# One megakernel of linear attention, cross-attention and a routed mixture: batch closing spread over two steps, attention norm folded into the output weights, weight pieces at other steps, mixture begun a step earlier

### Which function is being tuned?

```python
# 1: linear attention, 16 heads of 16; q and k are softmaxed apart
q, k, v = x @ Wq.T + bq, x @ Wk.T + bk, x @ Wv.T + bv       # split into heads
q = softmax(q, axis=-1)                                     # over a head's 16 channels
k = softmax(k, axis=-2)                                     # over the 1024 tokens of the batch
state = einsum('bhnd,bhne->bhde', k, v)
out = einsum('bhnd,bhde->bhne', q, state)
out = (out - mean(out)) * rsqrt(var(out) + 1e-5) * ln_g + ln_b
x = layernorm(x + out @ Wo.T + bo)
# 2: cross-attention, 8 heads of 32, on 77 context rows, with a mask
x = layernorm(x + softmax(x K^T * 32**-0.5 + b + mask) V)
# 3: mixture, 8 experts, 4 of them per token, 256 -> 1024 -> 256
w, idx = top_k(softmax(x @ router_w), 4); w = w / sum(w)
x = layernorm(x + sum_j w_j * (gelu(x @ up_w[idx_j]) @ down_w[idx_j]))
```

### What does the change do?

- PIECE_STEPS are other steps; the last is 35 where it was 36. With it MIX0 becomes 37, so 12 steps are mixed.
- The closing is split. In the step before it (`ending`) PE turns the key maximum, VectorE makes the diagonal, PE spreads it, and VectorE takes the maximum off K at the end of its step. In the closing step ScalarE takes the exponentials ahead of its other late work, PE makes the state after the context logits and ahead of the context values, and VectorE builds it before the value shares.
- Z isn't normed. Its mean is taken off by the weights: each row's mean over the inputs is subtracted from woT once, in step 1, and the reciprocal deviation is a factor in `first_sum`, one step later. z_ready is gone.
- The mask's product opens the sum of the context logits, ahead of the wait for x1T.
- The last weight piece is staged in place of wqkv and XA and no longer in place of V; the scratch of the early tables lies in eqp and cmpab; early_slots runs in step COUNT_STEP + 1.
- Outside the mixture GpSimd takes deviation 1 ahead of deviation 0.

```diff
@@ -70,7 +70,7 @@
 
 
 
-PIECE_STEPS = [2, 3, 4, 5, 6, 7, 8, 9, 12, 15, 18, 21, 24, 28, 32, 36]
+PIECE_STEPS = [2, 3, 4, 5, 7, 9, 11, 12, 13, 16, 18, 21, 23, 27, 30, 35]
 HALF_STEPS = [TB + 4 + HT * (half + 1) for half in range(HALVES)]
 STEPS = (TB + 1) * (B - 1) + HALF_STEPS[1] + 2
 
@@ -80,7 +80,7 @@
 COUNT_STEP = HALF_STEPS[1] + (TB + 1) * (EARLY_BATCHES - 1) + 2
 MIX0 = PIECE_STEPS[-1] + 2
 assert EARLY <= (TOPK * N * EARLY_BATCHES - EXP * (SLOTS - 1) + SLOTS - 1) // SLOTS
-assert MIX0 - 2 > COUNT_STEP and MIX0 - 2 > (TB + 1) * (B - 1) + TB
+assert MIX0 - 2 > COUNT_STEP + 1 and MIX0 - 2 >= (TB + 1) * (B - 1) + TB
 GROUPS_PER_STEP = HC // GRP
 MIXED = STEPS - MIX0
 assert MIXED < EARLY
@@ -103,7 +103,12 @@
 def closing(s):
 
     b, i = divmod(s, TB + 1)
-    return b if b < B and i == TB else None
+    return b if 0 <= b < B and i == TB else None
+
+
+def ending(s):
+
+    return closing(s + 1)
 
 
 def square_piece(s):
@@ -149,6 +154,7 @@
     use(tr, "x", 0)
     for half in range(CC):
         use(sm, "cv", half)
+    use(sm, "wm")
     for s in range(STEPS):
         a, after = first_tile(s), first_tile(s + 1)
         c0, c1, c2, c3, c4 = (chain_tile(s, d) for d in range(5))
@@ -162,8 +168,6 @@
             use(tr, "q", c0)
         if a is not None:
             use(big, "qkv", a)
-        if closing(s) is not None:
-            use(sm, "km", closing(s))
         if c2 is not None:
             use(tr, "x1", c2)
         if after is not None:
@@ -181,18 +185,20 @@
         if c3 is not None:
             use(tr, "pa", c3)
             use(tr, "pb", c3)
-        if closing(s) is not None:
-            use(sm, "kb", closing(s))
+        if ending(s) is not None:
+            use(sm, "km", ending(s))
         if c2 is not None:
             use(big, "lg", c2)
+        if closing(s) is not None:
+            for c in range(CC):
+                use(sm, "st", closing(s), c)
         if c3 is not None:
             use(sm, "pv", c3)
         if s < MIX0 and c4 is not None:
             use(tr, "x2", c4)
             use(sm, "rt", c4)
-        if closing(s) is not None:
-            for c in range(CC):
-                use(sm, "st", closing(s), c)
+        if ending(s) is not None:
+            use(sm, "kb", ending(s))
         for half in range(HALVES):
             b, i = divmod(s - HALF_STEPS[half], TB + 1)
             if i == 1 and 0 <= b < B:
...
@@ -371,8 +378,9 @@
         L = sb("L", [P, TB, EXP])
         lm = sb("lm", [P, TB])
         le = sb("le", [P, TB, EXP])
-        cmpa = sb("cmpa", [P, HT, EXP, EXP], BF16)
-        cmpb = sb("cmpb", [P, HT, EXP, EXP], BF16)
+        cmpab = sb("cmpab", [P, HT * EXP * EXP])
+        cmpa, cmpb = (cmpab[:, i * (HT * EXP * EXP // 2):(i + 1) * (HT * EXP * EXP // 2)].bitcast(BF16).rearrange("p (t a b) -> p t a b", t=HT, a=EXP)
+                      for i in range(2))
         eqp = sb("eqp", [P, 2, HT, TOPK, EXP])
         eqs, prods = eqp[:, 0], eqp[:, 1]
         lower = sb("lower", [P, EXP, EXP], BF16)
...
@@ -417,8 +426,15 @@
             assert carved[0] <= spare[0].shape[1]
             return at.rearrange("p (a b) -> p a b", b=shape[1]) if len(shape) == 2 else at
 
+        EK = EARLY_BATCHES * N // SLOTS
+        carved, spare = [0], [eqp[:, :, :, :, :].rearrange("p a t j e -> p (a t j e)")]
+        tiles1, start1, first1 = carve(EXP), carve(EXP), carve(EXP)
+        end1, steps1 = carve(EXP), carve(EK)
+        scaled1 = carve(EARLY, EXP)
+        carved[0], spare[0] = 0, cmpab[:, :]
+        past1, cmp1 = carve(EARLY, EXP + 1), carve(EXP, EK)
         LATE = ETILES - EARLY
-        carved, spare = [0], [Q[:, :, :].rearrange("p t c -> p (t c)")]
+        carved[0], spare[0] = 0, Q[:, :, :].rearrange("p t c -> p (t c)")
         cmpt, tiles, endt, start, first = carve(EXP, PER), carve(EXP), carve(EXP), carve(EXP), carve(EXP)
         steps, blocks, endb, startb = carve(PER), carve(EXP), carve(EXP), carve(EXP)
         past, hot, scaled = carve(LATE, EXP + 1), carve(LATE, EXP), carve(LATE, EXP)
...
@@ -479,7 +495,7 @@
 
             if n < 2 * EXP - 1:
                 return k["wd"][:, EXP - 1 - (n % 2 if n < 2 * EXP - 4 else 0)].rearrange("p s c h -> p (s c h)").bitcast(F32)
-            return V[:, :, :, :].rearrange("p t c m -> p (t c m)")[:, 0:CC * HID]
+            return load_place[:, :]
 
         places.close()
 
@@ -489,9 +505,9 @@
         xg = place("xg", [P, 2, SB, ROW // 2])
         xgT = place("xgT", [P, 2, 2 * CC, SLOTS], F16)
         h = place("h", [P, H_RING, GRP * SLOTS])
+        y = place("y", [P, 2, SB, C])
         rec = place("rec", [P, RING, SB, REC], I32)
         place("rest_of_rec", [P, RING, SB, 16 - REC], I32)
-        y = place("y", [P, 2, SB, C])
         hh = place("hh", [P, HALF_RING, GRP * SLOTS], F16)
         hl = place("hl", [P, HALF_RING, GRP * SLOTS], F16)
         place("rest_of_V", [P, TB * CC * (P + 1) - 2 * HALF_RING * GRP * SLOTS // 2])
...
@@ -588,7 +598,7 @@
                     sp.wait_ge(zeros_stored, 16 * 2 * SB)
                     sp.wait_ge(slots_cleared, 16 * (EXP * CAP // (P * INIT_SLOTS)))
                 elif n == 2 * EXP - 1:
-                    sp.wait_ge(sm_ready, SM["st", B - 1, CC - 1] + 1)
+                    sp.wait_ge(big_ready, BIG["qkv", NT - 1] + 1)
                     sp.wait_ge(w_split, n)
                 elif n >= 2:
                     sp.wait_ge(w_split, n - 1 if n < 2 * EXP - 4 else n)
@@ -816,12 +826,14 @@
                     inverse_deviation(2, c4)
                 if s >= MIX0:
                     gather(s - MIX0 + 2)
-                if c0 is not None:
+                if s >= MIX0 and c0 is not None:
                     inverse_deviation(0, c0)
                 if s == 4:
                     pool.wait_ge(slots_cleared, 16 * (EXP * CAP // (P * INIT_SLOTS)))
                 if c1 is not None:
                     inverse_deviation(1, c1)
+                if s < MIX0 and c0 is not None:
+                    inverse_deviation(0, c0)
                 if s == MIX0 - 1:
                     gather(0)
                     gather(1)
...
@@ -938,6 +950,12 @@
                     copy_turned(x1T, "x1", c2, XD ** -0.5)
                 if after is not None:
                     copy_turned(xT, "x", after)
+                b = closing(s)
+                if b is not None:
+                    for q in range(KG):
+                        act.wait_ge(ks_ready, KG * b + q + 1)
+                        at = slice(q * TB // KG, (q + 1) * TB // KG)
+                        act.activation(K[:, at, :], K[:, at, :], ACT.Exp).then_inc(ke_ready, 1)
                 for half in range(HALVES):
                     b, i = divmod(s - HALF_STEPS[half] - 1, TB + 1)
                     if i == 0 and 0 <= b < B:
@@ -950,12 +968,6 @@
                 if c3 is not None:
                     copy_probs("pa", c3)
                     copy_probs("pb", c3)
-                b = closing(s)
-                if b is not None:
-                    for q in range(KG):
-                        act.wait_ge(ks_ready, KG * b + q + 1)
-                        at = slice(q * TB // KG, (q + 1) * TB // KG)
-                        act.activation(K[:, at, :], K[:, at, :], ACT.Exp).then_inc(ke_ready, 1)
                 if c4 is not None:
                     high_rows(c4)
                     copy_turned(x2T, "x2", c4)
@@ -1022,6 +1034,13 @@
 
             for c in range(CC):
                 dve.tensor_scalar(woT[:, c, :], woT[:, c, :], gb[:, 0, c:c + 1], None, ALU.mult).then_inc(woT_ready, 1)
+
+            def centre_weights():
+                dve.wait_ge(woT_ready, CC)
+                means = small_wait(("wm",))
+                for c in range(CC):
+                    ins = dve.scalar_tensor_tensor(out=woT[:, c, :], in0=means[:, 0:C], scalar=-1.0 / C, in1=woT[:, c, :], op0=ALU.mult, op1=ALU.add)
+                ins.then_inc(sm_free, 1)
 
             def scale(n):
...
@@ -1310,9 +1329,11 @@
             def first_sum(g):
                 y_ = small_wait(("wo", g))
                 dve.wait_ge(xc_ready, g + 1)
+                dve.wait_ge(rstd_ready[0], g + 1)
                 if g >= 3:
                     dve.wait_ge(r2_ready, g - 2)
-                dve.tensor_tensor(X1[:, g % 3, :], y_[:, 0:C], XRES[:, g % 2, :], ALU.add).then_inc(sm_free, 1)
+                dve.scalar_tensor_tensor(out=X1[:, g % 3, :], in0=y_[:, 0:C], scalar=rstd[:, 0, g % 4:g % 4 + 1], in1=XRES[:, g % 2, :],
+                                         op0=ALU.mult, op1=ALU.add).then_inc(sm_free, 1)
 
             def logit_view(g):
                 return big_bank(("lg", g))[:, LOGIT0:LOGIT0 + XH * KEYS].rearrange("p (h k) -> p h k", h=XH)
...
@@ -1376,48 +1397,48 @@
                 a = first_tile(s)
                 c0, c1, c2, c3, c4 = (chain_tile(s, d) for d in range(5))
                 piece = split_piece(s)
-                close = closing(s)
+                close, end = closing(s), ending(s)
```

(115 more changed lines are left out.)

### What does the profiler show before the change?

One profiled execution on the slowest core, in us unless ns is written; L12 is line 12 of the kernel. 1 busy time (PEld: TensorE's weight loads), 2 busy tenths in 40 slices (PEclk: granted clock), 3 DMA queues, 4 the chain that ended last, 5 costly groups with the idle time before them and its releaser, 6 DMA issues.

```text
span 1256.1 us, 27061 instructions
## 1 busy us (share of the span) xinstructions
PE 1096.2 (87%) x8572; PEld 904.3 (72%) x8572; DVE 764.7 (61%) x1863; ACT 495.2 (39%) x913; POOL 645.5 (51%) x736
## 2 busy tenths in 40 slices
PE   6568977878887699988899999999999999999960
PEld 3345665656655488877788888888888888888750
DVE  2667978987897687754844444444444444444326
ACT  3754534544343255553233333333333333333214
POOL 3012317756673777766775455555555555554324
PEclk9878979979896799998999999999999999999985
DMA  6421223222212333433444654555544445563326
GB/s 176 154 91 59 93 75 104 74 65 80 77 38 64 72 62 76 71 64 68 65 76 77 134 85 77 77 77 77 77 77 77 77 77 77 77 77 60 64 55 243
DMA packets 163039, 105.07 MB, mean 84 GB/s; under 512 B 107596, under 2 KB 153856, under 8 KB 162656
## 3 DMA queue, kind: packets, MB, share of 16 engines
q1 hardware_dynamic: 132896, 67.67, 21.4%
q0 software_dynamic: 30016, 35.68, 19.7%
HBM read 51.91 MB, written 36.04 MB: 70 GB/s over the span
## 4 chain that ended last, share of the span: by engine, by line
PE 65%; DVE 15%; POOL 9%; issue 5%; DMA 3%; ACT 3%; SPq 0%; POOLq 0%; ACTq 0%; DVEq 0%
PE big L1663 25%; PE big L1682 13%; PE trans L1682 11%; PE big L1705 3%; POOL slot_records L779 3%; PE big L1604 2%; PE small L1751 2%; PE small L1615 2%; POOL early_sums L809 2%; PE trans L1533 2%; POOL rstd L755 1%; PE small L1583 1%; PE big L1707 1%; DVE stat L1047 1%; DVE w_down L1043 1%
## 5 line engine op out<-in xcount | busy, mean ns | idle before, releaser
L1663 PE MATMUL big<-xgT,w_up 128*128 128x256 f16 (+1 forms) x3456 | 408.0, 267 | 12.7 <-DMA xgT<-xg 10.1
L1663 PEld LDWEIGHTS big<-xgT,w_up 128*128 x3456 | 324.7, 98 | 55.9 <-issue 16.4
L902 ACT ACTIVATE h<-big,up_scale 128x512 f32<-128x512 f32 x270 | 185.5, 687 | 451.4 <-PE big L1663 437.6
L1296 DVE TENSOR_SCALAR hh<-h,h_scale 128x512 f16<-128x512 f32 x270 | 133.8, 496 | 312.5 <-ACT h L902 310.8
L809 POOL DMA_INDIRECT token_sums<-y,rec x99 | 163.2, 1649 | 244.5 <-ACT y L910 223.5
L1682 PE MATMUL big<-w_down,hh 128*128 x1264 | 216.8, 274 | 2.8 <-DVE hl L1298 2.5
L1298 DVE SCALAR_TENSOR_TENSOR hl<-h,h_scale,hh 128x512 f16<-128x512 f32 x270 | 203.0, 752 | 9.6
L1682 PE MATMUL big<-w_down,hl 128*128 x632 | 173.0, 274 | 0.0
L1682 PE MATMUL trans<-w_down,hh 128*128 x896 | 152.8, 273 | 2.6 <-DVE hl L1298 2.4
L779 POOL DMA_INDIRECT slot_records<-recs,posi x128 | 130.2, 1017 | 35.3 <-issue 33.6
L1682 PEld LDWEIGHTS big<-w_down,hh 128*128 128x128 f16 x1264 | 123.2, 98 | 20.8 <-issue 3.8
(11 more groups left out here) (249 smaller groups left out, 1512.4 us busy)
## 6 DMA issues: line engine op xcount, KB each, us to landing
w_down<-in_L_ffn_up_w_dram SPq DMA_DIRECT2D x8, 1024.0 KB, 5.0
w_down<-in_L_ffn_down_w_dram SPq DMA_DIRECT2D x7, 1024.0 KB, 5.7
XA<-in_x_dram SPq DMA_DIRECT2D x32, 128.0 KB, 2.6
XRES<-in_x_dram SPq DMA_DIRECT2D x32, 128.0 KB, 2.4
token_rows<-XR SPq DMA_DIRECT2D x32, 128.0 KB, 1.8
sums<-token_sums SPq DMA_DIRECT2D x8, 512.0 KB, 7.2
out_dram<-sums SPq DMA_DIRECT2D x8, 512.0 KB, 2.6
xgT<-xg SPq DMA_TRANSPOSE x135
```

The lines of the kernel that those rows point to most:

```text
L902: act.activation(h[:, i % H_RING, :], psu[up_bank(i)], ACT.Gelu_apprx_tanh, scale=k["up_scale"][:, t:t + 1]).then_inc(gelu_ready, 1)
L1296: dve.tensor_scalar(hh[:, i % HALF_RING, :], h[:, i % H_RING, :], k["h_scale"][:, t:t + 1], None, ALU.mult).then_inc(hh_ready, 1)
L1663: ins = pe.matmul(psu[up_bank(i)][:, j * size(t):(j + 1) * size(t)], w[:, ws, c, m:m + P], xgT[:, t % 2, xs * CC + c, 0:size(t)], start=(n ...
```

### How fast was the old version?

| | |
|---|---|
| median of 3 runs | 1259.43 us (1258.27 to 1266.05) |
| profiled execution, its span | 1256.1 us |
| PE, PEld busy | 1096.2 us (87%), 904.3 us (72%) |
| DVE busy | 764.7 us (61%) |
| POOL busy | 645.5 us (51%) |
| ACT busy | 495.2 us (39%) |
| chain that ended last | PE 65%, DVE 15%, POOL 9%, issue 5%, DMA 3%, ACT 3% |
| first expert product (L1663) | at 422.99 us |

### What happened to the run time?

The kernel needs nearly the same time, 0.46% less.

The changed kernel takes 1255.4 us (median of 20 runs, 1247.5 to 1264.2), the kernel before in 20 runs beside it 1260.1 us. The ratio is 0.9954, with a 95% interval of 0.9936 to 0.9972: about 5 us or 0.5% less, where 32 us less was forecast. The profiled execution took 1257.7 us, its span is 1255.8 us.

What follows compares the result with a forecast made beforehand. It took ordinary steps as near full on every engine, with the kernel waiting most at batch closings. Terms 22 + 6 + 3 + 5 - 2 = 34 us, less some for overlap, gave 1228 us, 8 in 10 between 1212 and 1245.

Steps and rivals of the forecast that it cites:

- closings: Closing and the step before: first half of the serial chain moved earlier, 34 us to 28 thrice, 4 at first; 22 us.
- norm of Z: Steps before the mixture: normalising Z leaves DVE, 0.41 us each, with its wait for GpSimd; 6 us over twenty-odd steps.
- pieces: Two weight pieces leave the first eight steps, saving 7 us; both return in later steps at 2 us each; 3 net.
- mixture: Mixture starts a step earlier: a 10 us step and an 11.4 us expert tile become one 16.5 us mixed step; 5 us.
- the fold of the norm into the weights: Folding the normalising of Z into the weights costs 2 us, once.
- VectorE paces the ordinary step: Ordinary step of about 10 us: DVE, 8.15 us busy against PE's 8.91, called an engine that paces it.
- this hole: Before the mixture: 11 us with PE 0.97 busy, forecast to stay since gather and transpose still follow on each other.
- another way in which it could go: Strongest rival: key shift delays routing, value product waits for state, pieces 11 to 13 crowd DVE and ScalarE; about 1262 us.

### Why was the prediction wrong?

The forecast was 1228 us from five terms: closings 22, norm of Z 6, pieces 3, mixture 5, and 2 off for the fold of the norm into the weights. The kernel took 1255.4. The direction was right. The main cause of the small outcome is that the largest term is almost empty: with the closing put back whole in one step the kernel took 1257.6 us, ratio 0.9986 to the kernel before against 0.9954 with it split, so that the split is worth about 4 us (anything from nothing to 8) and not 22. The rest went to a queue's order (6 us), to pieces whose new steps give nothing in the sum, and to steps in which TensorE's clock falls, for which the forecast had no term.

- **Closings: 34 us for a closing and the step ahead of it become 28, three times, and 4 us at the first closing (22 us). This step failed.** Such a pair of steps was shorter to begin with than the 34 us that I took: 32.6, 32.6 and 29.6 us. In the first two TensorE was busy for 25 to 26 us and VectorE for 25. The window of the first (start:end and length, then busy PE, PEld, DVE, ACT, POOL with counts, granted clock, DMA share, GB/s):

```profile
148.45:181.07 32.62, 25.98 (x127) 19.50 (x126) 24.55 (x76) 12.66 (x28) 4.89 (x11) 0.79 0.26 84
```

  Only some 7 us of the pair were free on TensorE, and I priced nearly all of them as gain. The one wait that I saw did go: 4.26 us ahead of the broadcast product became 1.31. Others came for it: the value product now stands behind the state in TensorE's two small banks, and at the second closing VectorE splits a weight piece before it builds the state, so TensorE stood 3.42 us there (1.19 in another execution of the same code). In the sum nothing was won: with the closing whole again (all else as changed) TensorE was idle 4.6 us in this pair, with it split 7.6 us in one execution and 4.6 in another. The three later pairs together took 94.8 us before and 94.6 with the closing split and the weight pieces at their old steps; with the pieces at the new steps they took 83.6 with the closing whole and 82.1 to 88.8 with it split. What changed the pairs was thus where pieces are split, not where the closing stands. Only at the first closing (steps 7 and 8) do the traces show a gain of the split, about 2 us (19.7 to 17.5) of the 4 forecast.

- **Norm of Z: 6 us, spread over all full steps, less 2 for the fold. The size was about right, its place wrong.** With the norm back on VectorE the kernel took 1262.7 us (ratio 1.0002), some 6 us more (1 to 11); the weights' centring stayed in both, and no run isolates the 2 us put on it. Nearly all of the difference lies in steps 9 to 11 (28.2 against 18.8 us), where few tiles are in the chain and TensorE waits for the normed Z at the start of each step (2.33, 2.69 and 1.38 us; without the norm 0.42 at most). In full steps 0.41 us less on VectorE moved nothing that can be seen. That VectorE paces the ordinary step was a wrong reading: in the step that the forecast went by, VectorE was busy 8.15 us of 10 and TensorE 8.91. So the size came out in part by luck, from other steps than those it was reckoned for.

- **Pieces: 7 us saved in the first steps, 4 given back, 3 net. The net failed: it is nothing.** With all pieces but the last back at their old steps the kernel took 1255.2 us against 1255.4. There was a saving: against that run the changed kernel is 3 us ahead at step 9 and 5 at step 12. It is paid back at once: steps 12 to 15 take 48.9 us instead of 39.8 before and 40.7 with the old steps, as three pieces at steps 11, 12 and 13 follow on each other, each with 3 us of VectorE and 4 of ScalarE in a step that both already fill. I had charged 2 us a piece; two pieces cost 8. A part of that comes back at the closings, as said above.

- **Mixture: a step and an expert tile, 21.4 us, become a mixed step of 16.5: 5 us. The term came out empty, for a wait that it left out.** From step 36 to the end the kernel before takes 864.6 us and the changed one 864.0. The sum is about right for a mixed step, but the first one took 23.0 us. In step 37 SyncE issues twelve loads of context values that wait for a value product late in that step, and the transposes of the next expert tile stand behind them in the same queue. TensorE waited 6.88 us. With the loads placed behind the transposes this wait was 1.33 us, the step took 17.4 us, step 36 to the end 857.3, and the kernel 1249.0 us (ratio 0.9911), 6 us less (1 to 10). In the kernel before the same loads stand in step 37 too, but this step is not yet mixed there, and TensorE waits for the first gather anyway (9.60 us; 6.61 in the changed kernel, where the forecast had this hole unchanged).

- **What the sum left out: the clock of TensorE, and the early tables.** From step 27 to 33 the changed kernel takes 85.8 us where the kernel before took 74.5. The windows of this stretch before, changed, and with spare products in the steps that split a piece (and the loads of the context values moved):

```profile
287.35:361.87 74.52, 64.86 (x338) 45.86 (x336) 64.06 (x194) 36.33 (x85) 51.81 (x76) 0.95 0.22 63
...
279.30:365.14 85.84, 72.86 (x337) 51.53 (x336) 66.96 (x199) 36.06 (x85) 51.43 (x76) 0.84 0.21 56
...
279.87:357.11 77.24, 66.21 (x349) 47.53 (x348) 67.88 (x203) 35.95 (x85) 53.70 (x77) 0.96 0.24 63
```

  TensorE has the same products and is busy 8 us longer, at a clock of 0.84 for 0.95. In the five runs without spare products in these steps the stretch took 81.3 to 87.8 us at 0.84 to 0.90, also with the pieces at their old steps (83.8 at 0.87): none of the parts put back alone brings it back. One part that no run put back is the place of the early tables. These sixteen small operations, one behind the other for 4.9 us on VectorE (349.09 to 354.01), now run in step 32; step 33 takes 14.6 us where it took 10.9, of which 1.7 are a product at half clock. Before, they ran in step 36. For the clock, the window of step 31 in the changed kernel; its two longest waits; then one context product at full clock and one in that step:

```profile
320.22:340.37 20.15, 16.68 (x57) 11.46 (x55) 14.69 (x44) 9.04 (x18) 12.08 (x18) 0.62 0.13 28
...
322.33 0.38 PE L1739 MATMUL small<-wsq,ones 128*128 128x1 f32 x2 [1.08 <-ACT w_up L898]
...
325.75 2.04 PE L1605 MATMUL small<-woT,zT 128*128 128x256 f32 x4 [1.92 <-DVE wcl L1048]
...
144.38 1.30 PE L1634 MATMUL big<-kbd,x1T 128*128 128x308 f32 x4
...
329.41 2.42 PE L1634 MATMUL big<-kbd,x1T 128*128 128x308 f32 x4
```

In this step a piece is split. TensorE stands 1.08 us for ScalarE's sum of squares and 1.92 us until VectorE has read that sum out of the shared small bank to make the scale, and from then on its products take nearly twice as long (the lower level of the clock, 1.2 GHz, for 2.4), and VectorE waits 2.25 us for them. With spare products in these waits, in eight steps that split a piece, and with the loads moved, the same step took 14.3 us at a clock of 1.00; with the loads moved alone 19.0 at 0.68. The kernel took 1242.2 us against 1249.0 (ratios 0.9859, 0.9809 to 0.9909, and 0.9911, 0.9882 to 0.9940). The steps show that the clock's fall costs several us there; that the whole kernel gains by it is likely and not shown, as the intervals overlap. How much of the 11 us between before and changed it is stays open, since the clock falls at other places from one execution to the next.

In the closing steps the same remedy gave nothing (1256.5 us): there the pair of steps 16 and 17 took 29.1 us at a clock of 0.94, and 29.1 at one of 0.82. Both had VectorE busy for 25.1 of them. That VectorE's load holds the pair at this length is read from the traces and not isolated by a run.

The Trainium skill, in "TensorE: Matmul & The Clock Gate", section "HAM oscillation — how this bites in real kernels", describes a kernel in which TensorE's waits for DMA let the clock drop, so that the work behind each wait begins at the lower rate. The step with spare products agrees in direction, with waits for other engines: 19.0 us without, 14.3 with. The pair of steps 16 and 17 is the counterexample to taking the clock for the price: it rose and the time did not move.

Ahead of the result I had named another way in which it could go: the value product waits for the state in the small banks, and the pieces of steps 11 to 13 crowd VectorE and ScalarE. Both are in the traces (3.42 us; 48.9 us for 39.8). Its time, 1262, was 7 us too long, as it left nothing of the norm's gain, which stayed.

Not settled: how the 9 us that steps 12 to 15 lose divide between VectorE, ScalarE and waits (spare products didn't move them: 49.7 us), what lengthens steps 27 to 33 besides the clock, and whether the closing split is worth 4 us or nothing, as the intervals touch.

### What carries over to other kernels?

Before a wait is priced as gain, take the window that holds it and subtract the busiest engine's time: what is left over is about all that can be won while the work in it stays, and an order that removes one wait often puts the next one where a shared bank or a queue ties two chains together. When a stage is moved to start a step earlier, go through every queue of that step, the DMA issuer's above all, for an entry that waits on late work and stands ahead of what the new stage needs. And when pieces of side work are moved, price the steps that receive them from a step that already holds one, not from an average.

### What was not expected of the hardware?

- TensorE fell to half clock after waits as short as 1.08 and 1.92 us within one step, with products between them; and the same step of closely related kernels ran at a clock of 0.88, 0.61 and 1.00 (step 22: 14.6, 19.7 and, with spare products, 13.6 us). The 20 runs of the changed kernel spread from 1247.5 us (mean clock 0.939) to 1264.2 (0.925). The Trainium skill, in "TensorE: Matmul & The Clock Gate", section "What's actually happening", calls the number of products that a kernel runs at the lower rate at its start "run-variable"; here it is the mean clock over the whole kernel that differs from run to run. A single profile therefore can't tell a difference of 5 us between two such kernels, and the lengths of stretches given here, each from one execution, are to be read with that in mind.
- Six products that nobody needs, put into the waits of a step, made it 4.7 us shorter (19.0 to 14.3).
